# Rows of the expert slots: scattered by position before, gathered by a table of tokens after

**Profiler page.** How to read it: one execution, slowest core, us unless ns; L and a number is a source line. 1 busy time by engine, 2 the same in 40 slices (tenths; PEclk the granted TensorE clock), 3 DMA queues, 4 the chain that set the end, 5 groups by cost and what they waited for, 6 DMA issues and landing times.

```text
span 691.2 us, 15803 instructions
## 1 busy us (share of the span) xinstructions
PE 601.9 (87%) x4622; PEld 463.6 (67%) x4622; DVE 518.0 (75%) x1179; ACT 397.6 (58%) x826; POOL 333.5 (48%) x650
## 2 busy tenths in 40 slices
PE   6999999998999799999996789999998777457776
PEld 5788888875555564778885668888886433146554
DVE  3689999984999974254224699999998388689994
ACT  1577777773333133154331367777777277679992
POOL 1232655534998443611113634333333378476772
PEclk9899999999999999999998799999998799859999
DMA  8301500010336820442224200000000000000101
GB/s 287 144 3 33 177 0 0 0 33 15 62 67 221 331 97 31 168 146 77 92 69 151 62 26 9 3 1 0 0 0 1 1 1 0 0 1 2 58 4 62
DMA packets 23043, 42.07 MB, mean 61 GB/s; under 512 B 3056, under 2 KB 18048, under 8 KB 21840
## 3 DMA queue, kind: packets, MB, share of 16 engines
q1 hardware_dynamic: 19504, 31.14, 14.1%
q0 software_dynamic: 3488, 10.28, 4.4%
HBM read 31.15 MB, written 10.26 MB: 60 GB/s over the span
## 4 chain that ended last, share of the span: by engine, by line
PE 58%; issue 14%; DVE 13%; ACT 7%; POOL 6%; another core or an unknown queue 1%; DVEq 1%; DMA 1%; SPq 0%; POOLq 0%; ACTq 0%
PE ps L801 6%; PE ps L1237 6%; PE ps L334 6%; PE ps L362 5%; PE ps L372 4%; PE ps L321 4%; PE ps L1109 4%; PE ps L382 4%; PE ps L344 3%; PE ps L1247 3%; DVE work L576 3%; DVE work L582 2%; PE ps L399 2%; PE ps L1883 2%; ACT wide L1836 2%
## 5 line engine op out<-in xcount | busy, mean ns | idle before, releaser
L497 ACT COPY wide<-ps 128x512 f32<-128x512 f32 x126 | 74.4, 593 | 42.9 <-PE ps L334 40.5
L229 POOL TENSOR_TENSOR var_eps<-mv,powers 128x1 f32<-128x1 f32 x80 | 16.7, 209 | 154.0 <-DVE mv L220 153.9
L576 DVE TENSOR_REDUCE work<-ps 128x8 f32<-128x1024 f32 x64 | 77.9, 1217 | 13.1 <-PE ps L321 13.0
L492 ACT ACTIVATE work<-work 128x1024 f32<-128x1024 f32 x64 | 68.4, 1069 | 19.2 <-DVE work L582 19.1
L334 PE MATMUL ps<-ident,work 128*128 128x128 f32 x512 | 76.2, 281 | 3.6 <-ACT wide L497 1.4
L582 DVE TENSOR_TENSOR work<-ps,work 128x1024 f32<-128x1024 f32 x64 | 77.9, 1217 | 0.6
L334 PEld LDWEIGHTS ps<-ident,work 128*128 128x128 f32 x512 | 59.3, 144 | 20.0 <-issue 14.0
L232 POOL TENSOR_TENSOR rstd<-var_eps,powers 128x1 f32<-128x1 f32 x80 | 45.0, 562 | 6.3
L362 PE MATMUL ps<-xnT,w_qkv 128*128 128x128 f32 x256 | 39.2, 300 | 9.8 <-DVE work L582 8.0
L1883 PE MATMUL ps<-w_o,wide 128*128 128x128 f32 x256 | 33.9, 290 | 15.0 <-DVE w_o L1929 15.0
L1284 POOL DMA_DIRECT2D sorted_y<-work x23 | 14.3, 621 | 65.3 <-DVE work L1279 65.3
(11 more groups left out here) (225 smaller groups left out, 1557.3 us busy)
## 6 DMA issues: line engine op xcount, KB each, us to landing
wide<-in_expert_gu SPq DMA_DIRECT2D x1, 4096.0 KB, 15.3
sorted_x<-small POOLq DMA_DIRECT2D x1, 2944.0 KB, 11.8
work<-sorted_x SPq DMA_DIRECT2D x23, 128.0 KB, 2.0
sorted_y<-work POOLq DMA_DIRECT2D x23, 128.0 KB, 2.0
xn_all<-in_ctx_rev_t SPq DMA_DIRECT2D x1, 2048.0 KB, 10.7
small<-hank SPq DMA_DIRECT2D x16, 128.0 KB, 3.8
w_qkv<-hank SPq DMA_DIRECT2D x16, 128.0 KB, 3.8
wide<-in_expert_d SPq DMA_DIRECT2D x1, 2048.0 KB, 9.9
```

What stands on the lines that cost most here:

```text
L492: act.activation(prob2[g], prob2[g], ACT.Exp, scale=ATT_SCALE).then_inc(s["exp"], 1)
L497: act.copy(probT[r], turned(t, r)).then_inc(s["pT"], 1)
L576: dve.tensor_reduce(mxs[:, 8 * g:8 * g + 8], S2[g], AX.X, ALU.max).then_inc(s["mx"], 1)
```

**Starting point.**

| what | before |
|---|---|
| measured time | 688.24 us (687.5 to 689.6) |
| the profiled execution's own time | 692.89 us |
| its span | 691.2 us |
| PE busy, mean granted clock | 601.9 us (87%), 0.956 |
| DVE, ACT, POOL busy | 518.0, 397.6, 333.5 us |
| on the chain that ended last: PE, issue, DVE, ACT, POOL | 58%, 14%, 13%, 7%, 6% |
| one slot in the chain on PE: 0.22 + 0.22 + 1.73 + 0.86 us | 3.03 us |
| store of the zeros, 2944 KB, in the first attention | 11.8 us to landing |
| load of one slot, store of one y, 128 KB each | 2.0 us to landing each |

**Reference program.**

```python
def _L0_ffn_ref(hidden_states, router_w, w1, v1, w2, shared_gate, shared_up, shared_down):
    def _glu(x, wg, wu, wd):
        return jax.nn.silu(x @ wg) * (x @ wu) @ wd
    x = hidden_states.reshape(-1, H)
    logits = x @ router_w.T
    top_vals, top_idx = jax.lax.top_k(logits, 1)
    expert_weights = jax.nn.sigmoid(top_vals)
    dense_w = jnp.zeros((T, E), x.dtype).at[jnp.arange(T)[:, None], top_idx].set(expert_weights)
    out = jnp.zeros_like(x)
    for e in range(E):
        out = out + dense_w[:, e:e + 1] * _glu(x, w1[e], v1[e], w2[e])
    return out + _glu(x, shared_gate.T, shared_up.T, shared_down.T)

x = x + _L0_ffn_ref(_layernorm(x, axis=-1), ...)
x = x + _L1_attn_ref(_layernorm(x, axis=-1), ...)     # the stage that follows
```

**Patch.** The scatter and the zeros are gone. SyncE stores the normalized tiles in token order in DRAM (`tokens`). DVE makes two sets of marks: for each token its row in the slot as 128 zeros and a one (`hot`), and in the column of its slot the tile's and the row's number (`marks`). PE multiplies them over 16 tiles, which gives for each row of each slot the token that belongs there (`index`; an empty row names token 0). GpSimd gathers each slot's rows from `tokens` by that table, into the same two buffers; SyncE stores y. Of the eight downs, two are ahead of the slots and six behind; six filler products ahead of the first slot are gone. The mask's buffer is moved.

```diff
@@ dve_positions
-                dve.tensor_copy(pos, posf).then_inc(s["pos"], 1)
+                step(dve.tensor_scalar(slot_f, posf, 1.0 / P, 0.5 / P - 0.5, ALU.mult, ALU.add))
+                step(dve.tensor_scalar(slot_f, slot_f, MAGIC, MAGIC, ALU.add, ALU.subtract))
+                step(dve.scalar_tensor_tensor(digit, slot_f, -float(P), posf, ALU.mult, ALU.add))
+                dve_piece(dve, 1, 3)
+                step(dve.tensor_tensor(in_slot, slot_f.unsqueeze(2).broadcast_to([P, NB, NS]),
+                                       slot_no.unsqueeze(1).broadcast_to([P, NB, NS]), ALU.is_equal))
+                step(dve.tensor_tensor(marks[:, :, 0:NS], in_slot,
+                                       of_tile.unsqueeze(2).broadcast_to([P, NB, NS]), ALU.mult))
+                step(dve.tensor_scalar(marks[:, :, NS:], in_slot, of_row, None, ALU.mult))
+                hot_rows(dve, 0, HOT_FIRST)
+                dve_piece(dve, 2, 1)
+                step(hot_rows(dve, HOT_FIRST, NB))
...
+                dve_piece(dve, 2, 3)
+                dve.wait_ge(s["index_ps"], 1)
+                step(dve.tensor_reduce(row_f, INDEX.rearrange("p (k s) -> p s k", s=NS), AX.X, ALU.add))
+                step(dve.tensor_copy(index, row_f))
+                dve_piece(dve, 3, 1)
+                dve.tensor_copy(pos, posf).then_inc(s["pos"], 1)
+                dve_piece(dve, 3, 3)
+            def hot_rows(eng, first, last):
+                return eng.tensor_tensor(
+                    hot[:, first * P:last * P].rearrange("p (t r) -> p t r", r=P),
+                    digit[:, first:last].unsqueeze(2).broadcast_to([P, last - first, P]),
+                    place.unsqueeze(1).broadcast_to([P, last - first, P]), ALU.is_equal)
+            def pe_index(pe):
+                pe.wait_ge(s["route"], ROUTE["hot"])
+                for t in range(NB):
+                    mm = pe.matmul(INDEX, hot[:, t * P:(t + 1) * P], marks[:, t, :], start=(t == 0),
+                                   stop=(t == NB - 1))
+                mm.then_inc(s["index_ps"], 1)
-            DOWN_FIRST = 6
+            DOWN_FIRST = 2
@@ gpsimd
-            def pool_slot(pool, t, u, i):
-                if in_range(t):
-                    pool.wait_ge(s["y"], t + 1)
-                    pool.dma_start(sorted_y[ds(t * P, P), :], y[u]).then_inc(s[f"stored{u}"], 16)
+            def pool_slot(pool, t, u):
+                wait(pool, s["xsT_ps"], t - 1)
+                pool.indirect_dma_start(out=xs[u], out_offset=None, in_=tokens,
+                                        in_offset=bass.IndirectOffsetOnAxis(ap=index[:, t:t + 1], axis=0)
+                                        ).then_inc(s[f"xs{u}"], 16)
-                for t in range(NB):
-                    pool.indirect_dma_start(out=sorted_x, out_offset=bass.IndirectOffsetOnAxis(
-                        ap=pos[:, t:t + 1], axis=0), in_=tile_of(xn_all, t), in_offset=None
-                        ).then_inc(gathered[5] if t < NB // 2 else s["scattered"], 16)
+                pool.wait_ge(s["x_stored"], 16 * 4)
+                pool.wait_ge(s["route"], ROUTE["index"])
+                for t in range(NS):
+                    pool_slot(pool, t, t % 2)
@@ sync
-                sp.wait_ge(gathered[5], 16 * (NB // 2))
+                for t in range(0, NB, 4):
+                    store_tokens(sp, t, t + 4)
+                sp.wait_ge(s["x_stored"], 16 * 4)
+                sp.wait_ge(f.xnT_ps, f.base + NB)
+                sp.wait_ge(s["route"], ROUTE["index"])
                 beside_slots("sp", sp, "weights 0")
-                sp.wait_ge(s["scattered"], 16 * (NB // 2))
-                for t in range(3):
-                    load_slot(sp, t, t % 2)
                 beside_slots("sp", sp, "weights 1")
-                load_slot(sp, 3, 1)
                 beside_slots("sp", sp, "weights 2")
-                sp.wait_ge(s["x_shared"], DOWN_FIRST)
                 beside_slots("sp", sp, "mask")
+                for t in range(2):
+                    store_slot(sp, t, t)
...
@@ tensor
-                pieces(pe, pe_piece)
+                pe_piece(pe, 1, 3)
+                for p in range(4):
+                    pe_piece(pe, 2, p)
+                pe_index(pe)
+                for p in range(4):
+                    pe_piece(pe, 3, p)
                 pe_shared(pe, 0, DOWN_FIRST)
...
-                keep_busy(pe, ps[5], ident, 6)
@@ vector
                 slots("dve", dve, dve_slot, 0, 1)
-                dve_down(dve, DOWN_FIRST)
+                for q in range(DOWN_FIRST, NB // 2 - 2):
+                    dve_down(dve, q)
                 beside_slots("dve", dve, "later")
                 beside_slots("dve", dve, "later end")
                 dve_gathered(dve, 0, 1)
@@ beside, in the second attention
                 if name == "dve amid" and t == -2:
+                    dve_down(eng, NB // 2 - 2)
                     dve_down(eng, NB // 2 - 1)
```

More of the change, by code:

```diff
@@ L81, in __init__ @@
     def __init__(self, tensor, scalar, vector, gpsimd, x_ready=None, sync=None, summed=None,
-                 scattered=None, zeroed=None, pool_zero=None, sync_weights=None, weights=None,
+                 sync_weights=None, weights=None,
                  beside=None, done=None, mask=None, follow=None, start=None, early=None, amid=None):
@@ L85, in __init__ @@
         self.x_ready, self.sync, self.summed = x_ready, sync, summed
-        self.scattered, self.zeroed, self.pool_zero = scattered, zeroed, pool_zero
         self.sync_weights, self.weights = sync_weights, weights
@@ L142, in build @@
         slot_iota = sb("slot_iota", NS + NE + NE * NE)
+        places = sb("places", P + NB + 1)
         psum = ctx.enter_context(nc.psum_tensor("ps", [P, 8 * 512], F32))[:, :]
@@ L162, in build @@
         hank = nc.dram_tensor("hank", [CH, 2 * D], F32).ap()
-        sorted_x = nc.dram_tensor("sorted_x", [NS * P, D], F32).ap()
+        tokens = nc.dram_tensor("tokens", [NB * P, D], F32).ap()
         sorted_y = nc.dram_tensor("sorted_y", [NS * P, D], F32).ap()
@@ L958, in experts @@
             s = {k: sem(f"moe_{k}") for k in (
-                "o_ps", "x_conv", "lg_ps", "route", "rank", "count", "zero",
-                "gate_exp", "gate", "pos", "expert", "zeroed", "scattered", "sh_g0", "sh_g1",
+                "o_ps", "x_conv", "lg_ps", "route", "rank", "count", "x_stored",
+                "gate_exp", "gate", "pos", "expert", "index_ps", "sh_g0", "sh_g1",
                 "sh_silu", "sh_u0", "sh_u1", "sh_h", "sh_y", "x_shared",
@@ L965, in experts @@
             GROUPS = [0, 1, 2, 4, 8, 13, 15, NB]
-            FIRST_HALF = [0, 0, 0, 0, 0, NB // 2, 0]
             ROWS = {-1: (2, 4), 0: (4, 7), 1: (7, 10), 2: (10, 13), 3: (13, 15), 4: (15, NB)}
@@ L993, in experts @@
             expert_of = cut(NS).bitcast(I32)
-            zeros = small[:, 520:776]
+            place, of_tile, of_row = places[:, 0:P], places[:, P:P + NB], places[:, P + NB:]
+            slot_f, digit, row_f, index = cut(NB), cut(NB), cut(NS), cut(NS).bitcast(U32)
+            hot = outT[:, 0:1024].bitcast(BF16)
+            marks = outT[:, 1024:1024 + NB * NS].bitcast(BF16).rearrange("p (t s) -> p t s", s=2 * NS)
+            in_slot = outT[:, 1536:1536 + NB * NS].rearrange("p (t s) -> p t s", s=NS)
+            INDEX = ps[3][:, D:D + 2 * NS]
+            HOT_FIRST = NB // 2
+            ROUTE = {"hot": 19, "index": 23}
             slot_no, prefer, lower = slot_iota[:, 0:NS], slot_iota[:, NS:NS + NE], slot_iota[:, NS + NE:]
@@ L1066, in dve_positions @@
                 step(dve.tensor_reduce(posf, te(val), AX.X, ALU.add))
-                dve.tensor_copy(pos, posf).then_inc(s["pos"], 1)
+                step(dve.tensor_scalar(slot_f, posf, 1.0 / P, 0.5 / P - 0.5, ALU.mult, ALU.add))
[10 more added lines that the diff above has]
+                step(hot_rows(dve, HOT_FIRST, NB))
+                assert n[0] == ROUTE["hot"]
                 step(dve.tensor_tensor(te(cmp), slot_no.unsqueeze(2).broadcast_to([P, NS, NE]),
@@ L1072, in dve_positions @@
                 dve.tensor_scalar(expert_of, esum, -1.0, None, ALU.add).then_inc(s["expert"], 1)
+                dve_piece(dve, 2, 3)
+                dve.wait_ge(s["index_ps"], 1)
+                step(dve.tensor_reduce(row_f, INDEX.rearrange("p (k s) -> p s k", s=NS), AX.X, ALU.add))
+                step(dve.tensor_copy(index, row_f))
+                assert n[0] == ROUTE["index"]
+                dve_piece(dve, 3, 1)
[12 more added lines that the diff above has]
+                mm.then_inc(s["index_ps"], 1)
             def dve_gate(dve):
@@ L1093, in pe_positions @@
                 mm.then_inc(s["count"], 1)
-            DOWN_FIRST = 6
-            DOWN_BANK = [0, 1, 2, 3, 6, 7, 0, 1]
+            DOWN_FIRST = 2
+            DOWN_BANK = [0, 1, 2, 3, 0, 1, 2, 3]
             def pe_half(pe, n, p, kt):
@@ L1162, in pe_shared @@
                         pe.wait_ge(s["x_conv"], NB)
[L1163 to L1166, removed]
```

(64 more changed lines are left out.)

**Estimate beforehand.** PE bounds the slots at 3.03 us each, unchanged, so the change acts at the two ends: 8.6 us gained ahead, 3.5 lost behind, 1 gained by the clock; 688.2 - 6.1 = 682.1 us, predicted 682, range 677.5 to 687.

**Effect.** Run time went down by 0.91%.

| | before | after |
|---|---|---|
| measured time, median of 6 runs each | 689.32 us (687.5 to 690.92) | 684.02 us (679.47 to 685.75) |
| ratio after / before | | 0.9909, 95% interval 0.9882 to 0.9936 |
| the profiled execution, its span | 692.89, 691.2 us | 681.92, 680.1 us |

The ratio is a gain of 6.3 us (0.0091 x 689.3), with 4.4 to 8.1 us as its interval. The two profiled executions lie 11.1 us apart in span (that of before took longer than all six timed runs of its kernel, that of after is in the lower half of its own), so the parts of the span have to be told apart before the sum is read.

What follows compares the result with a forecast made beforehand.

Steps and rivals of the forecast that it cites:

- the base: Time of the kernel before, 688.2 us, from which the prediction took 6.1 us to reach 682.1 us.
- The start of the slots: Ahead of the slots: first slot's products start near 287.5 us instead of 296.10, 8.6 us earlier.
- the table of tokens would be ready long before PE had finished: Ahead of the slots: table product near 276 us, index near 277, first gather landing near 282, PE's pieces ending near 283.
- The marks on DVE: Ahead of the slots: DVE's making of the marks for the token table costs an estimated 4 us.
- The way behind the slots: Last slot to the fillers of L71: 12.7 us instead of 9.4, a loss of 3.3 to 3.5 us.
- The clock: First attention tile: a shorter PE gap keeps the clock up for products at about half speed, 1 us gained.
- The rival: In the slots: gathers taking 7 us, over 6.06, cost 18 us in all, some 700 us; chance of slower 0.12.
- this wait: Ahead of the slots: DVE's wait of 6.33 us falls out with the earlier start of the slots.

**Why the prediction was right.**

**The main cause.** The first expert slot (128 sorted rows) had to wait for two things that ended together: PE's work for the shared expert, which closes with six "downs" of 1.7 us each, and GpSimd's scatter of all rows in 16 transfers, with the load of the first slot behind it. The change lifts both, four downs going behind the slots and the rows coming by gathers, and neither alone measured as a gain. Timeline before:

```profile
289.25 0.96 POOL L1301 DMA_INDIRECT sorted_x<-xn_all,small  x1 [0.30 <-issue]
...
291.66 3.61 SPq L1200 DMA_DIRECT2D work<-sorted_x  x3
...
292.67 0.69 PE L1170 MATMUL ps<-w_sh,work 128*128 128x256 f32 x2 [0.26 <-issue]
...
295.83 0.44 PE L1212 MATMUL ps<-ident,work 128*128 128x128 f32 x2 [0.91 <-DVE x L1178]
```

The last transfer of the scatter is issued at 289.25 us, the first slot's load at 291.66, and at 2.0 us to landing it is there near 293.7; the last down ends at 293.36. With the downs moved alone the kernel measured 0.9998 of the time before (0.996 to 1.0036): PE stood idle for 6.50 us until the first slot's rows were loaded. With the table and the gathers alone, six downs still ahead, it measured 1.0017 (0.9979 to 1.0055): PE worked through all downs and the first slot's products started 28.56 us after the token ranks (PE's product for each token's place within its expert) instead of 30.28. With both they start 21.65 us after them, 8.63 us sooner, and the time is 0.9909 (0.9882 to 0.9936), 6.3 us less. The zeros, which the change drops too, are no visible part of it: with their store put back the kernel took 684.48 us against 684.02, and the stretch from the ranks to the attention's fourth tile was 0.11 us longer. The forecast of 682 us is 2.0 us below the 684.02 measured; 1.1 us of that is the base, which was 688.24 us when it was made and is 689.32 us here.

**The start of the slots.** The prediction put the first slot's products at 287.5 us, 8.6 us earlier than before; they started at 286.66 us. Of these 9.44 us, 0.81 were there when the ranks were made, and 8.63 us are left counted from the ranks. Its step that the table of tokens would be ready long before PE had finished the gate and up products of the shared expert held: `index` near 277 us was expected, and it was there at 275.94. The marks on DVE, estimated at 4 us, took 3.95 us of work (0.54 + 0.55 + 0.41 + 1.23 + 1.22); the three small steps ahead of them and the two that read the product out are 0.9 us more, which the estimate left out.

**The way behind the slots.** With six downs behind the slots instead of two, the prediction expected 12.7 us from the last slot to the fillers (ten products of PE ahead of the second attention) and 12.61 were measured, against 9.37 before, for the reason given: DVE adds four downs, does two steps on the weights (1.24 and 1.23 us) and only then takes the rows that were gathered back, which are no longer what it waits for. What the prediction did not say is that the last two of the downs moved behind gain nothing there: with four ahead and four behind the kernel took 683.7 us, ratio 0.9917, since the 3.46 us by which the slots then start later are won back as 9.27 us instead of 12.61 behind them. PE's idle time behind the slots had room for two more downs, and the rest lengthens the way.

**The clock.** The prediction counted 1 us for a better granted clock, and the sum came out (6.1 us, against 6.3 by the ratio and 5.3 by the medians), but it put that microsecond in the wrong place: on products of the first attention tile which, it said, had run at about half speed because of PE's gap behind the slots. That step failed, and it was luck that another place gave a gain of nearly the same size. Windows of PE before: the gap, the ten fillers, and the slow products (us, PE busy and count, granted clock, DMA share, GB/s).

```profile
371.90:377.80 5.90, 0.06 (x1) 0.73 0.61 195
377.80:380.40 2.60, 2.52 (x12) 0.50 0.88 364
389.00:395.00 6.00, 5.86 (x23) 0.50 0.15 44
```

And after:

```profile
369.40:371.60 2.20, 0.03 (x1) 1.00 0.76 246
371.60:373.10 1.50, 1.43 (x12) 1.00 0.92 344
381.50:387.00 5.50, 5.47 (x22) 0.50 0.13 35
```

With 5.9 us of idle time before them the fillers ran at a granted clock of 0.50, the 1.2 GHz level, and took 2.48 us; with 2.2 us of idle time they ran at 1.00, 2.4 GHz, and took 1.35 us. From the start of the fillers to the attention's first products it takes 2.23 us instead of 3.57, and this 1.34 us is the gain. The slow products are untouched: 0.50 in both kernels, eight products of L362 in 2.05 us in both. They do not follow the gap behind the slots but one inside the first attention tile, where PE waits 2.5 us for DVE and had worked 1.5 us of the 4.6 to 4.7 us before. The Trainium skill, on the page "TensorE: Matmul & The Clock Gate", section "What's actually happening", says that the throttled clock is the default and that activity releases it. The trace agrees, with 0.50 after 5.9 us of idle time. The kernel with the downs moved alone shows it once more, with 6.4 us idle and then 0.51 in its first slot, whose eight products took 3.62 us instead of 1.89.

**The rival.** The strongest way to be slower was a gather of slot rows that does not come back within two slots, 6.06 us. The prediction judged it by the 4.7 us that the gathers behind the slots had taken before. The gathers of slot rows landed in less while the slots ran. DMA issues after, in four windows one below the other (276 to 278 us, 285 to 287, 289 to 300, 300 to 346): tiles, queue, count, median us from issue to landing.

```profile
work<-tokens,small POOLq DMA_INDIRECT x1, 6.7
...
work<-tokens,small POOLq DMA_INDIRECT x1, 2.7
...
work<-tokens,small POOLq DMA_INDIRECT x4, 3.4
...
work<-tokens,small POOLq DMA_INDIRECT x15, 3.0
```

The first gather took 6.7 us, beside two megabytes of weights, and so did the second, issued at 278.21 us. That is more than 6.06 us, but 9.8 us lay between the first one's issue and the first slot's products. From 285 us on it was 2.7 us, then 3.4 and, for the last fifteen, 3.0 in the median, and none of these 21 gathers took more than 4.2 us. PE waited once for rows in the whole stretch, 0.3 us at the third slot, and the 23 slots took 72.40 us against 72.41 us before. The Trainium skill, on the page "DMA: Bandwidth & Descriptors", section "Anatomy of one DMA — SWDGE (gpsimd) path", gives about 2.0 us fixed plus the bytes at 436 GB/s, by which a gather of 128 KB would be an estimated 2.3 us. The quickest here took 2.7 us and the last fifteen 3.0 in the median, 0.4 and 0.7 us more than that estimate, and the measurement decides.

**What the rest of the span holds.** The profiled executions differ by 11.1 us, the measured medians by 5.3 and the ratio by 6.3. Of the 11.1 us, 7.33 lie in the stretch of the change, 0.81 before it (the first eight projections of the program, at about 7.7 us, took 2.07 us in the one and 1.33 in the other) and 2.96 behind it. All of the 2.96 lies in the last 88 to 91 us of the span, where PE runs the same 416 matmuls at a mean granted clock of 0.87 before and 0.91 after. That part took 88.24 to 88.82 us in the changed kernel and three of the kernels with parts of the change, and 90.59 us at 0.88 in the changed kernel with the zeros put back, so it does not follow the change. I read the last two as the spread of executions, since runs of the changed kernel alone differ by 6.3 us, but no run here isolates them.

**What stays open.** In the kernel before DVE stood idle for 6.33 us during the downs, released by something that the profile does not name. The prediction let this wait fall out with the scatter; it gave no reason. No trace of the changed kernel or of the four experiments has this wait. PE itself worked on almost all that time: its downs end at 293.36 us and DVE's last add at 295.77, and PE waited 0.91 us for that add at its second turn (the transposing products ahead of the second slot). So the wait can have delayed the slots by about a microsecond at most, and neither kernel with one half of the change, both without the wait, measured faster than before. What released DVE was not found, and whether it comes in every run of that kernel was not tried.

**What to carry to other kernels.**

When two limits end together, taking away either one can measure as nothing; read what is second in line before an edit is judged, and try the two together. Work moved from ahead of a stretch to behind it is free only as far as an idle time is there to take it, and after that it was an even trade here (3.46 us for 3.34). This scatter had to be complete before the first slot could be loaded, since a slot's rows can come from any tile, but a gather by an inverted table delivers the first rows with the first transfer, and the table cost about 5 us on DVE, which had room for it.

**What I had not expected of the hardware.**

An idle stretch of PE cost twice. After 5.9 us and after 6.4 us without work its next products ran at a granted clock of 0.50 to 0.51 (2.48 us for ten fillers instead of 1.35; 3.62 us for a slot's eight products instead of 1.89), and after 2.2 us they ran at full clock. Gathers of 128 rows of 1 KB from DRAM, some reading one and the same row for the empty places of a slot, landed in 2.7 us at the quickest, in 3.0 us in the median of the last fifteen, and in 6.7 us for the two beside two megabytes of weights, while SyncE's plain loads of the same 128 KB took 2.0 us. The scatter's cost was its length: 16 transfers at 1.27 us each from GpSimd, about 20 us, of which the first slot had to wait for all.
